# Graph attention without mask tiles: maximum over rescaled counts, two of three units over PSUM, first maximum taken in the update

## The chip, the cores and the metric

The kernel runs on one core of one Trainium2 chip. Its time is the device time of one execution in microseconds (us): before the change 2420.61 us, the median of three runs (2420.12 to 2431.34). All arithmetic of the part looked at here is float32; a table of edge counts is stored in fp8.

Five engines work side by side and meet at semaphores: TensorE (PE in the profile, its weight loads PEld), VectorE (DVE), ScalarE (ACT), GpSimd (POOL) and the sync engine (SP), which issues transfers. TensorE, and nothing else, writes matmul results into PSUM; VectorE and ScalarE read and write PSUM and SBUF.

## The reference, cut to what matters

The whole program is four graph layers over 3125 nodes and 50000 edges, each followed by a layer norm. The change touches the end of the third layer and the fourth:

```python
# third layer (gated messages), its end
upd = silu(concat([h, aggr]) @ U1 + c1) @ U2 + c2
x = layernorm(x + (h + upd))                    # h is x
# fourth layer (attention), two heads of 64
h = (feat @ W).reshape(N, 2, 64)
el = sum(h * attn_l, -1);  er = sum(h * attn_r, -1)
e = leaky_relu(el[src] + er[dst], 0.2)
m = segment_max(e, dst)
ee = exp(e - m[dst]);  s = segment_sum(ee, dst);  alpha = ee / s[dst]
out = relu(segment_sum(alpha * h[src], dst) + gat_bias)
x = layernorm(x + relu(out @ lin_W + lin_b))
```

## The kernel before

Nodes are cut into 25 blocks of 125 (`NB`, `P`), and blocks into seven groups of destination blocks (`GROUPS`): six of four blocks (500 columns) and a last one of one block (125 columns). The edges have become a dense table `C` (`counts`): for every source block i and every destination column how many edges there are, times 16 (`C1`), in fp8. Attention is computed densely: every source node against every destination, weighted by the count, so absent edges drop out by a zero.

**Update (`update_nodes`).** A pipeline over the seven groups, steps s = 0 to 8. In step s TensorE does `first_product(s)` (L1580), transposes X and aggr of group s + 1 (L1571), does `second_product(s - 1)` (L1590), transposes the finished X of group s - 2 (L1602) and forms its heads (`heads_of`, L1612). VectorE does `hidden(s)` (L1692), `normalize(s - 1)` (L1681, L1684 and a layer norm shared with ScalarE) and `logits_of(s - 2)`: copy the heads (L1699), multiply them by the attention vectors (L1702) and sum (L1707), which gives el and er. ScalarE does the sigmoid, the copies out of PSUM and the square root and scaling of the layer norm; sigmoid and square root need different function tables, so each step has two table loads. GpSimd does nothing after its constants.

**Attention (`attention`).** A unit is one source block i against one destination group for one head: 50 units for each group, 350 in all, in the order that `group_steps` gives; step s of group g is its unit s. For each unit:

- the argument of the exponential is made in one of two ways. Even units: `leak` (VectorE, L2131) into the tile `leaky` in SBUF. Odd units: `high` (ScalarE, relu, L1997) into one of two PSUM tiles `pz`, onto which TensorE adds a low part (`add_low`, L1894);
- `exp` on ScalarE (L2009 from SBUF, L2006 from PSUM) into one of four tiles `e`;
- `weigh` on VectorE, one step later: min with 1, times the count (L2141), into one of six tiles `w`;
- `product` on TensorE, two steps later (L1900), accumulating numerator and denominator in PSUM.

TensorE takes its orders in the order written: in step s first `add_low` of unit s + 2, then `product` of unit s - 2.

The maximum m of a group needs the largest el among the sources that have an edge. ScalarE makes a mask tile of C, `mask` (L1976), hugely negative where there is no edge; VectorE folds it in, `take_best` (L2097, two heads, so two instructions for each source block, each waiting for the one before), and after 25 blocks TensorE transposes the result (L1871), VectorE reduces it (`take_top`, L2107 and eleven short operations after it) and TensorE spreads it over rows (L1883). For group g + 1 this goes on inside the steps of group g (`mask_at`); for the first group it stands alone ahead of the steps. GpSimd subtracts one of these rows from the other for each head (`apart`, L1844, 14 times in all); `high` reads the difference.

## Time and profile before

| what | value |
|---|---|
| median of three runs | 2420.61 us |
| the profiled execution | 2424.47 us |
| its span, first to last instruction | 2422.7 us |
| mean granted clock of TensorE | 0.931 of full speed |
| busy share PE / DVE / ACT / POOL | 84% / 65% / 50% / 35% |
| update, TensorE's first to VectorE's last instruction | 1682.4 to 1798.3 us |
| attention | 1799.7 us to the end |

The shares of the busy time are averages over very different layers. The changed part begins at about 1675 us and is less than a third of the span, so its stretches are what is read. Lines are those of the kernel before; start times count from the first instruction.

### The profile page before, as it was taken

What the parts mean: (1) busy time and instruction counts of PE and PEld (TensorE: products, weight loads), DVE (VectorE), ACT (ScalarE), POOL (GpSimd) and SP (SyncE); (2) the same over time, 40 slices, a digit from 0 to 9 for tenths busy, and PEclk for the clock granted to TensorE, in tenths of its full rate; (3) what the DMA queues carried; (4) which work ended last, traced back from release to release, by engine and by line L of the source; (5) the groups of instructions that cost most, each with busy time, mean ns of one, the idle gap of its engine ahead of it and who ended that gap; (6) DMA issues with size and microseconds to landing.
All of it is one profiled execution on the core that took longest, in us unless ns stands there. A gap on an engine that the chain in (4) does not pass through costs nothing. (4 is left out here: it accounts for less than half of the span.)

```text
span 2422.7 us, 36760 instructions
## 1 busy us (share of the span) xinstructions
PE 2037.5 (84%) x9303; PEld 1140.0 (47%) x9304; DVE 1567.1 (65%) x3808; ACT 1211.0 (50%) x1924; POOL 843.8 (35%) x901
## 2 busy tenths in 40 slices
PE   4777779999999997599999999996954767877797
PEld 2333435555555454477777777774641222222224
DVE  6999832311121233477777777774478999999996
ACT  2489812322222222355555454552545778778786
POOL 3677800011121223577777777773000000000000
PEclk8999789999999999799999999998976999899997
DMA  5300010010000010233333333333000000000000
GB/s 179 110 1 1 1 28 2 5 3 1 6 2 1 6 27 21 76 106 103 102 106 103 101 102 103 99 103 58 1 6 1 1 1 9 9 1 9 9 1 21
DMA packets 130493, 98.42 MB, mean 41 GB/s; under 512 B 77115, under 2 KB 115598, under 8 KB 130098
## 3 DMA queue, kind: packets, MB, share of 16 engines
q0 software_dynamic: 22848, 70.61, 10.4%
q1 hardware_dynamic: 103942, 22.74, 5.1%
q10 hardware_dynamic: 3564, 3.40, 0.4%
q8 instruction: 64, 1.05, 0.2%
q14 instruction: 75, 0.61, 0.1%
HBM read 89.41 MB, written 20.03 MB: 45 GB/s over the span
## 5 line engine op out<-in xcount | busy, mean ns | idle before, releaser
L1005 PE MATMUL cv_py<-counts,part 125*128 125x500 fp8e4 (+1 forms) x2800 | 536.4, 353 | 0.7 <-ACT cv_W L1119 0.7
L1355 POOL DMA_INDIRECT gm_hs<-table,gm_slot x416 | 450.0, 1082 | 182.7 <-issue 100.8
L1900 PE MATMUL at_pn<-at_w,heads 125*65 125x500 f32 (+1 forms) x700 | 349.2, 609 | 105.4 <-DVE at_w L2141 104.9
L1387 PE MATMUL gm_pg<-gm_W,gm_hid 128*128 128x256 f32 x1664 | 388.5, 387 | 0.0
L1005 PEld LDWEIGHTS cv_py<-counts,part 125*128 125x128 f16 x2800 | 257.8, 98 | 274.0 <-issue 5.2
L1387 PEld LDWEIGHTS gm_pg<-gm_W,gm_hid 128*128 128x128 f32 x1664 | 308.7, 190 | 82.6 <-issue 44.6
L1420 ACT ACTIVATE gm_high<-gm_gate 128x1024 f16<-128x1024 f32 x104 | 109.9, 1057 | 261.4 <-DVE gm_gate L1455 261.4
L779 PE MATMUL cs_acc<-cs_oh_k,cs_oh_s 128*125 128x500 bf16 x547 | 172.2, 436 | 70.9 <-DVE cs_oh_k L732 39.6
L2141 DVE SCALAR_TENSOR_TENSOR at_w<-at_e,counts 125x500 f32<-125x500 f32 (+1 forms) x350 | 212.4, 624 | 13.6 <-ACT at_e L2006 11.6
L2097 DVE SCALAR_TENSOR_TENSOR at_best<-at_masks,logit,at_best 125x500 f32<-125x500 f32 (+1 forms) x336 | 212.1, 676 | 0.8 <-ACT at_masks L1976 0.8
L1461 DVE SCALAR_TENSOR_TENSOR gm_low<-gm_gate,gm_high 128x1024 f16<-128x1024 f32 x104 | 127.5, 1226 | 125.2 <-ACT gm_high L1420 116.7
L1472 DVE SCALAR_TENSOR_TENSOR aggr<-gm_pa,aggr 125x256 f32 x416 | 175.5, 422 | 45.1 <-DVE aggr L1472 0.5
L1900 PEld LDWEIGHTS at_pn<-at_w,heads 125*65 125x65 f32 x700 | 82.5, 149 | 242.2 <-DVE at_w L2141 197.3
L1107 POOL TENSOR_TENSOR cv_work<-cv_work,row_gamma 125x1024 f32<-125x1024 f32 (+1 forms) x21 | 44.4, 2113 | 394.1 <-ACT cv_work L1145 394.1
L732 DVE TENSOR_SCALAR cs_oh_k<-cs_iota,slot_key 128x500 bf16<-128x500 int16 x547 | 181.4, 351 | 0.0
L1142 ACT ACTIVATE cv_rs<-cv_mv,cv_eps 125x4 f32<-125x4 f32 (+1 forms) x35 | 10.4, 297 | 324.5 <-DVE cv_mv L1195 324.5
L700 POOL TENSOR_SCALAR cs_oh_s<-cs_iota_lane,slot_lane 128x128 bf16<-128x128 int16 x136 | 145.1, 1073 | 52.5 <-PE cs_acc L779 49.8
L1216 DVE SCALAR_TENSOR_TENSOR cv_a<-cv_po,dinv,row_b 125x256 f32<-125x256 f32 x75 | 31.3, 477 | 196.6 <-PE cv_po L972 196.6
L779 PEld LDWEIGHTS cs_acc<-cs_oh_k,cs_oh_s 128*125 128x125 bf16 x547 | 79.0, 145 | 158.0 <-issue 126.7
L1844 POOL TENSOR_TENSOR at_apart<-at_rows 125x500 f32<-125x500 f32 (+1 forms) x14 | 18.8, 1340 | 362.8 <-ACT at_rows L1985 362.8
L1373 PE MATMUL gm_ph<-gm_attr_t,gm_W 64*128 64x256 f32 x832 | 119.9, 407 | 28.6 <-DVE gm_b2p L1442 22.6
L2009 ACT ACTIVATE at_e<-at_leaky,at_el_low 125x500 f32<-125x500 f32 (+1 forms) x175 | 115.7, 661 | 54.1 <-DVE at_w L2141 53.3
(315 smaller groups left out, 3085.5 us busy)
## 6 DMA issues: line engine op xcount, KB each, us to landing
gm_attr_t<-attr_t SPq DMA_DIRECT2D x416, 32.0 KB
attr_t<-in_edge_attr_t POOLq DMA_DIRECT2D x1, 12500.0 KB, 43.5
edge_all<-pairs SPq DMA_DIRECT2D x416, 1.0 KB, 1.6
gm_hs<-table,gm_slot POOLq DMA_INDIRECT x416
X<-in_x ACTq DMA_DIRECT2D x5, 625.0 KB
table<-X SPq DMA_DIRECT2D x6, 500.0 KB
out<-at_y POOLq DMA_DIRECT2D x6, 500.0 KB, 8.2
pairs<-nat SPq DMA_DIRECT2D x1, 768.0 KB
```

The source lines that it names most:

```text
L700: g.tensor_scalar(oh_s[:, t % RING, :], iota_lane[:], tab["slot_lane"][:, t:t + 1], None, ALU.is_equal).then_inc(narrow, 1)
L732: v.tensor_scalar(oh_k[:, r, :], iota[:], tab["slot_key"][:, t:t + 1], None, ALU.is_equal).then_inc(onehot, 1)
L779: nc.tensor.matmul(acc[0:P, bass.ds(banks[t % (3 * BLOCK)], 1), 0:W * NB].rearrange("p a n -> p (a n)"), oh_s[:, t % RING, 0:P], oh_k[:, t ...
L1005: m = nc.tensor.matmul(py[:, (L * NG + g) % 2, h, 0:k * P], part[:, i, h * 128:(h + 1) * 128], C[:, i, s0 * P:(s0 + k) * P], start=first a ...
L1355: p.indirect_dma_start(out=hs[:, q, j, :], out_offset=None, in_=dram["table"], in_offset=bass.IndirectOffsetOnAxis(ap=slot[:, q, j:j + 1], ...
L1373: m = nc.tensor.matmul(ph[:, r, i, :], W1[half, i * 128:(i + 1) * 128], attr_t[half, q, :], start=True, stop=True)
L1387: m = nc.tensor.matmul(pg[:, j, :], hid[:, q, j % 2, i, j // 2 * ET:(j // 2 + 1) * ET], W2[:, i, :], start=False, stop=False, skip_group_c ...
L1461: v.scalar_tensor_tensor(low[:, q, :, :], msg[:, q, :, :], 64.0, high[:, q, :, :], ALU.mult, ALU.subtract).then_inc(lowd, 1)
L1472: v.scalar_tensor_tensor(s, pa[:, q, j, :], 1.0 / 128, s, ALU.mult, ALU.add).then_inc(added, 1)
L1900: nc.tensor.matmul(pn[:, n % 2, 0:k * P], H[:, i, n % 2, :], w[:, u % WB, 0:k * P], start=first, stop=last).then_inc(used, 1)
L2097: ins = v.scalar_tensor_tensor(b, t, logit[:, 0, i, h:h + 1], b, ALU.min, ALU.max)
L2141: v.scalar_tensor_tensor(w[:, u % WB, 0:k * P], e[:, q, 0:k * P], 1.0, C[:, i, s0 * P:(s0 + k) * P], ALU.min, ALU.mult).then_inc(weighed, 1)
```

## The change

The maximum no longer uses masks. In the update each el is turned into a `level` between 0.5 and 15.5: el times 7.5 over a bound on |el|, plus 8. The bound is the square root of 1.01 times 256 times the squared norm of the vector that gives el. A count is 16 or more where there is an edge and 0 where there is none, so min(count, level) is the level or zero, and `take_best` reads the counts themselves. `take_top` turns the best level back with the bound, in three operations where four stood.

el and er come out of TensorE: W times the attention vectors is put as four more columns beside W in `W3`, and `heads_of` has two more matmuls of four columns for each block. VectorE's multiplication and sum go, two copies and two short operations stay. The sum x2 + bias is prepared by GpSimd as x + bias/2 (`shifted`), so that `normalize` has one operation where two stood.

`take_best` of the first group goes into the update: in step s for the source blocks of group s - 3, ahead of `normalize`, and what is left behind the last step.

Two of three attention units go over PSUM (`in_psum`) where one of two did; `high` of a unit is still issued behind `exp` three units before it.

```diff
+REACH, MID = C1 / 2 - 0.5, C1 / 2
+SLACK = 2e-6
...
+                p.wait_ge(halved, 1)
+                for g, (s0, k) in enumerate(GROUPS):
+                    need(p, taken, g - 1)
+                    p.tensor_tensor(shifted[:, g % 2, 0:k, :], X[:, s0:s0 + k, :], half_c2[:].broadcast_to((P, k, D)),
+                                    ALU.add).then_inc(shiftd, 1)
...
                     for j in range(k):
                         for i in range(2):
-                            m = nc.tensor.matmul(pt[0:P, 2, j * 128:(j + 1) * 128], xt[:, i, j * P:(j + 1) * P], W3[:, i, :],
-                                                 start=i == 0, stop=i == 1)
+                            nc.tensor.matmul(pt[0:P, 2, j * 128:(j + 1) * 128], xt[:, i, j * P:(j + 1) * P],
+                                             W3[:, i, 0:128], start=i == 0, stop=i == 1)
+                        for i in range(2):
+                            m = nc.tensor.matmul(pt[0:P, 3, j * 4:(j + 1) * 4], xt[:, i, j * P:(j + 1) * P],
+                                                 W3[:, i, 128:132], start=i == 0, stop=i == 1)
...
+                    if s == 0:
+                        a.wait_ge(summed_w, 1)
+                        a.activation(bound[:, 0, :], po[:, 0, 0:2], ACT.Sqrt, bias=tiny[:], scale=D * 1.01).then_inc(bounded, 1)
...
-                    v.tensor_tensor(z[:, 0:k, :], po[:, 0:k, :],
-                                    c2[:].rearrange("p (a f) -> p a f", a=1).broadcast_to((P, k, D)), ALU.add).then_inc(taken, 1)
+                    v.wait_ge(shiftd, g + 1)
+                    v.scalar_tensor_tensor(z[:, 0:k, :], shifted[:, g % 2, 0:k, :], 2.0, po[:, 0:k, :], ALU.mult,
+                                           ALU.add).then_inc(taken, 1)
                     v.wait_ge(taken, g + 1)
-                    link(v.scalar_tensor_tensor(z[:, 0:k, :], X[:, s0:s0 + k, :], 2.0, z[:, 0:k, :], ALU.mult, ALU.add))
...
-                    for i in range(2):
-                        m = v.tensor_tensor(prod[:, i, 0:k, :], pt[0:P, 2, 0:k * 128].rearrange("p (k d) -> p k d", d=128),
-                                            al[:, i:i + 1, :].broadcast_to((P, k, 128)), ALU.mult)
-                    m.then_inc(heads_out, 1)
+                    v.tensor_copy(logit[:, :, s0:s0 + k, :].rearrange("p i k h -> p k i h"),
+                                  pt[0:P, 3, 0:k * 4].rearrange("p (k i h) -> p k i h", i=2, h=2)).then_inc(heads_out, 1)
                     v.wait_ge(heads_out, g + 1)
-                    for i in range(2):
-                        link(v.tensor_reduce(tab["logit"][:, i, s0:s0 + k, :],
...
+                    for h in range(2):
+                        m = v.tensor_scalar(level[:, s0:s0 + k, h], logit[:, 0, s0:s0 + k, h], per[:, h:h + 1], MID,
+                                            ALU.mult, ALU.add)
+                    m.then_inc(leveled, 1)
...
                 for s in range(NG + 2):
                     if s < NG:
                         hidden(s)
...
+                    for i in blocks_at(s - 1):
+                        v.wait_ge(leveled, s - 2)
+                        take_best(i)
                     if 0 <= s - 1 < NG:
                         normalize(s - 1)
                     if s >= 2:
                         logits_of(s - 2)
+                for i in blocks_at(NG + 1):
+                    v.wait_ge(leveled, NG)
+                    take_best(i)
...
         def in_psum(u):
 
-            return u % 2 == 1
-
-        def mask_at(s):
+            return u % 3 != 0
...
-                    if u < 4:
+                    if u < 3:
                         a.wait_ge(pz_begun, 2)
                     else:
-                        a.wait_ge(exps, u - 3)
+                        a.wait_ge(exps, u - 2)
...
-                            for i_ in mask_at(s):
-                                mask(g + 1, i_)
...
-                        t = masks[:, u % EB, 0:k * P]
+                        t = C[:, i, s0 * P:(s0 + k) * P]
...
-                for i in range(NB):
-                    take_best(0, i)
                 take_top(0)
-                for u in range(0, AHEAD, 2):
+                for u in range(0, AHEAD, 3):
                     leak(u)
```

How the instructions stand now is shown at three places. First VectorE, from the last steps of the update to the first maximum of the attention (un_ and at_ are the tiles of the two parts). Before:

```order
L1699 COPY heads<-un_pt 125x8x64
L1702 TENSOR_TENSOR un_prod<-un_pt,un_al 125x512 x2
L1707 TENSOR_REDUCE logit<-un_prod 125x8 x2
L1699 COPY heads<-un_pt 125x2x64
L1702 TENSOR_TENSOR un_prod<-un_pt,un_al 125x128 x2
L1707 TENSOR_REDUCE logit<-un_prod 125x2 x2
L2080 TENSOR_SCALAR at_el_low<-logit 125x50
L2081 TENSOR_SCALAR at_el_rest<-logit 125x50
L2094 TENSOR_SCALAR at_best<-at_masks,logit 125x500 x2
L2097 SCALAR_TENSOR_TENSOR at_best<-at_masks,logit,at_best 125x500 x48
L2107 TENSOR_REDUCE at_top<-at_prow 125x2x4
```

And now, from step 7's levels on:

```order
L1755 TENSOR_SCALAR level<-logit,un_per 125x4 x2
L1719 SCALAR_TENSOR_TENSOR best<-counts,level,best 125x500 x8
L1749 COPY heads<-un_pt 125x2x64
L1751 COPY logit<-un_pt 125x2x2
L1755 TENSOR_SCALAR level<-logit,un_per 125x1 x2
L1719 SCALAR_TENSOR_TENSOR best<-counts,level,best 125x500 x2
L2140 TENSOR_SCALAR at_el_low<-logit 125x50
L2141 TENSOR_SCALAR at_el_rest<-logit 125x50
L2142 SCALAR_TENSOR_TENSOR at_er_off<-bound,logit 125x50
L2168 TENSOR_REDUCE at_top<-at_prow 125x2x4
```

The 50 operations ahead of `at_top` are gone from the attention; their last ten stand at the update's end, behind the levels of group 5 and of group 6.

Second TensorE in step 4 of the update, from the transposes of aggr to the next step. Before:

```order
L1571 MATMUL un_pt<-un_eye,aggr 128x125 x8
L1590 MATMUL un_po<-un_U,un_hid 125x256 x8
L1602 MATMUL un_pt<-un_eye,X 128x125 x8
L1612 MATMUL un_pt<-un_W,un_xt 125x128 x8
L1580 MATMUL un_ph<-un_cat,un_U 128x500 x8
```

And now, as far as the second block of the heads (the pairs of 128 and 4 columns go on for four blocks):

```order
L1595 MATMUL un_pt<-un_eye,aggr 128x125 x8
L1615 MATMUL un_po<-un_U,un_hid 125x256 x8
L1627 MATMUL un_pt<-un_eye,X 128x125 x8
L1637 MATMUL un_pt<-un_W,un_xt 125x128 x2
L1640 MATMUL un_pt<-un_W,un_xt 125x4 x2
L1637 MATMUL un_pt<-un_W,un_xt 125x128 x2
```

Eight matmuls of four columns stand between the transposes and the next step, in every step that has four blocks.

Third ScalarE inside the steps of the first attention group. Before:

```order
L2006 ACTIVATE at_e<-at_pz,at_el_low 125x500
L1976 ACTIVATE at_masks<-counts,at_minus_half 125x500
L2009 ACTIVATE at_e<-at_leaky,at_el_low 125x500
L1997 ACTIVATE at_pz<-at_apart,at_el_rest 125x500
L2006 ACTIVATE at_e<-at_pz,at_el_low 125x500
```

And now:

```order
L2073 ACTIVATE at_e<-at_leaky,at_el_low 125x500
L2070 ACTIVATE at_e<-at_pz,at_el_low 125x500
L2061 ACTIVATE at_pz<-at_apart,at_el_rest 125x500
L2070 ACTIVATE at_e<-at_pz,at_el_low 125x500
L2061 ACTIVATE at_pz<-at_apart,at_el_rest 125x500
```

The masks are gone, and two of three `at_e` read `at_pz`, each with an `at_pz` behind it.

## Rows read from the trace of the kernel before

**Rows 1.** the page's chain that ended last, shares of the span by line.

```profile
DVE at_w L2141 5%; DVE at_best L2097 5%; DVE at_leaky L2131 2%; PE at_pn L1900 2%; PE at_pz L1894 0%; ACT at_e L2009 0%; ACT at_e L2006 0%; DVE at_st L2211 0%; DVE at_z L2209 0%; PE at_prow L1883 0%; DVE at_z L2205 0%; DVE at_top L2107 0%; ACT at_pz L1997 0%; ACT at_y L2066 0%; DVE at_o L2198 0%
```

**Rows 2.** windows: stretch, length, busy us of PE, PEld, DVE, ACT, POOL; PEclk.

```profile
1743.60:1759.40 15.80, 14.72 (x74) 10.26 (x73) 9.11 (x20) 9.11 (x11) 0.00 (x0) 1.00 0.00 1
...
1774.00:1798.40 24.40, 15.51 (x92) 13.38 (x90) 18.59 (x47) 11.18 (x19) 0.00 (x0) 0.85 0.00 1
...
1804.80:1837.40 32.60, 1.13 (x3) 0.31 (x3) 32.45 (x52) 14.94 (x21) 0.00 (x0) 0.50 0.00 0
...
2022.00:2113.00 91.00, 70.77 (x177) 21.48 (x176) 89.67 (x158) 70.72 (x115) 4.46 (x4) 0.90 0.02 7
...
2086.00:2098.00 12.00, 11.16 (x17) 3.17 (x17) 12.00 (x23) 9.55 (x14) 0.00 (x0) 0.50 0.00 0
...
2296.00:2320.00 24.00, 22.54 (x63) 7.15 (x63) 23.86 (x52) 21.52 (x42) 0.28 (x1) 1.00 0.00 1
```

**Rows 3.** timeline, first us of attention: start, us, engine, work [idle before].

```profile
1806.03 31.28 DVE L2097 SCALAR_TENSOR_TENSOR at_best<-at_masks,logit,at_best 125x500 f32<-125x500 f32 x48
...
1837.37 2.04 PE L1871 MATMUL at_prow<-at_eye,at_best 125*125 125x125 f32 x8 [31.45 <-DVE at_best L2097]
```

**Rows 4.** timeline, one middle stage of the update.

```profile
1755.68 1.23 DVE L1681 TENSOR_TENSOR un_z<-un_po,un_c 125x1024 f32<-125x1024 f32 x1 [3.00 <-PE un_po L1590]
...
1757.58 1.82 PEld L1612 LDWEIGHTS un_pt<-un_W,un_xt 128*125 128x125 f32 x16 [1.32 <-ACT un_xt L1651]
```

**Rows 5.** timeline, the last stages of the update.

```profile
1785.07 2.07 ACT L1499 ACTIVATE X<-un_z,un_nm,un_rs 125x256 f32<-125x256 f32 x4 [0.44 <-DVE un_nm L1492]
...
1789.82 3.78 PE L1612 MATMUL un_pt<-un_W,un_xt 128*125 128x128 f32 x16 [1.08 <-ACT un_xt L1651]
```

**Rows 6.** groups of the update: times, busy us, mean ns, idle before.

```profile
L1702 DVE TENSOR_TENSOR un_prod<-un_pt,un_al 125x512 f32<-125x512 f32 (+1 forms) x14 | 8.2, 624 | 0.0
...
L1707 DVE TENSOR_REDUCE logit<-un_prod 125x8 f32<-125x512 f32 (+1 forms) x14 | 8.8, 629 | 0.5
```

**Rows 7.** groups of one attention group, 91 us: count, busy us, mean ns, idle.

```profile
L2131 DVE SCALAR_TENSOR_TENSOR at_leaky<-at_rows,at_el_rest 125x500 f32<-125x500 f32 x26 | 20.0, 768 | 1.3 <-ACT at_rows L1985 1.2
...
L2006 ACT ACTIVATE at_e<-at_pz,at_el_low 125x500 f32<-125x500 f32 x26 | 17.4, 670 | 6.8 <-DVE at_w L2141 3.8 <-PE at_pz L1894 3.0
...
L1976 ACT ACTIVATE at_masks<-counts,at_minus_half 125x500 f32<-125x500 fp8e4 x25 | 17.5, 699 | 0.0
...
L1997 ACT ACTIVATE at_pz<-at_apart,at_el_rest 125x500 f32<-125x500 f32 x25 | 16.7, 667 | 0.3 <-POOL at_apart L1844 0.3
...
L1894 PE MATMUL at_pz<-at_low_row,at_ones 3*125 3x500 bf16 x25 | 11.2, 449 | 0.0
```

**Rows 8.** timeline of DVE in the attention.

```profile
2074.33 1.38 DVE L2097 SCALAR_TENSOR_TENSOR at_best<-at_masks,logit,at_best 125x500 f32<-125x500 f32 x2
...
2075.63 0.67 DVE L2141 SCALAR_TENSOR_TENSOR at_w<-at_e,counts 125x500 f32<-125x500 f32 x1
...
2076.22 0.73 DVE L2131 SCALAR_TENSOR_TENSOR at_leaky<-at_rows,at_el_rest 125x500 f32<-125x500 f32 x1
...
2076.87 0.67 DVE L2141 SCALAR_TENSOR_TENSOR at_w<-at_e,counts 125x500 f32<-125x500 f32 x1
```

**Rows 9.** waits of the same 91 us: engine, line, awaited: us, times, longest.

```profile
ACT at_e L2006 <- PE at_pz L1894: 3.0, 4, 1.4
```

**Rows 10.** the page's groups of two DVE operations of one shape.

```profile
L1472 DVE SCALAR_TENSOR_TENSOR aggr<-gm_pa,aggr 125x256 f32 x416 | 175.5, 422 | 45.1 <-DVE aggr L1472 0.5
...
L1216 DVE SCALAR_TENSOR_TENSOR cv_a<-cv_po,dinv,row_b 125x256 f32<-125x256 f32 x75 | 31.3, 477 | 196.6 <-PE cv_po L972 196.6
```

**Rows 11.** timeline, GpSimd beside DVE, a layer and an attention group.

```profile
908.73 2.34 POOL L1107 TENSOR_TENSOR cv_work<-cv_work,row_gamma 125x1024 f32<-125x1024 f32 x1 [17.33 <-ACT cv_work L1145]
...
2061.27 1.33 POOL L1844 TENSOR_TENSOR at_apart<-at_rows 125x500 f32<-125x500 f32 x1 [38.03 <-ACT at_rows L1985]
...
2061.41 1.72 DVE L2131 SCALAR_TENSOR_TENSOR at_leaky<-at_rows,at_el_rest 125x500 f32<-125x500 f32 x1
```

143 lines of the change are left out of this document (90 added, 53 removed).

## The prediction

> **What bounds the kernel now.** I read the chain that ended last first. In the part that changes it names VectorE's `at_w`, `at_best` and `at_leaky` ahead of any line of TensorE or ScalarE [rows 1]. Then the windows by stage, since three different things bound there [rows 2]. In a middle step of the update (the 15.8 us from 1743.6) TensorE is busy 14.72 us at full clock, VectorE and ScalarE 9.11 us each: TensorE sets the step. From 1774 to 1798.4, the last steps, no engine is full: there the hand-over from layer norm to transposes to heads sets the time. From 1804.8 to 1837.4 VectorE works alone, 32.45 of 32.6 us. In a full attention group (91 us from 2022) VectorE is busy 89.67 us, ScalarE 70.72, TensorE 70.77 at a granted clock of 0.90. In the sixth group, whose successor has one block only, VectorE (23.86 of 24 us), TensorE (22.54) and ScalarE (21.52) are close together. So time saved on VectorE counts in five groups nearly in full, in the sixth in part.
>
> **First maximum, out of the attention's start.** 50 operations leave; 48 of them take 31.28 us, and TensorE sits idle for 31.45 us ahead of the transposes because of them [rows 3]. That gap goes; what is late next is the transfer that both engines wait for already, so no more can be gained than this. `take_top` has one short operation less; VectorE's first fold of the next group no longer waits for a mask, against which a second `high` now stands ahead of the first exponential. I take these together as -1. Term 1: **-32.3** (-31 to -33.5).
>
> **Logits out of TensorE.** Each four-block step gets 16 more weight loads and short matmuls (8 matmuls, each recorded twice). The loads of the 128-column ones take 1.82 us for 16, 0.114 each, and the matmuls go at the same pace [rows 4]. With four columns the matmul itself is next to nothing and the load should set the pace: 16 x 0.114 = 1.8 us for each step. If the loads hid altogether it would be 0, if each cost what a record costs at the lower clock (3.78/16 = 0.24 [rows 5]) 3.8. Steps 2 to 5 are TensorE's, so four times 1.8. Term 2: **+7.3** (0 to 15). The Trainium skill (TensorE: Matmul & The Clock Gate, LDWEIGHTS) has a load cost its column count divided by 1.2 in ns, whatever the matmul behind it does; that would be 104 ns for 125 columns, an estimate of 1.7 us a step, and it speaks against reading four extra columns as free.
>
> **Folds inside the update.** A fold of one block is two dependent operations. In the attention such a pair starts 1.30 us ahead of the next work, an `at_w` takes 0.59 and an `at_leaky` 0.65 from start to start [rows 8]. Does reading fp8 make it quicker? `at_w` reads the counts and is 0.06 shorter, but it also has a constant where the fold has a scalar for each partition; two operations of one shape elsewhere, both float32, differ alike: 422 ns with a constant, 477 with a scalar for each partition [rows 10]. So I keep 1.30 (at 1.18 everything with 50 folds would be 3 us cheaper). Four blocks are 5.2 us. In a middle step VectorE waits 3.00 us for TensorE ahead of `normalize` [rows 4]; the folds fill this and push the norm by 2.2 us, of which the single operation that replaces two gives 1.2 back. ScalarE and TensorE have more than that to spare, so steps 3 and 4 stay TensorE's.
>
> The tail has no such cover. From the times of rows 5: step 5 is short, so about 2.1 us of its folds reach `hidden(6)`. Ahead of `normalize(5)` stand 5.2 us more, less 1.2 for the merged operation: the scaling of X at 1785.07 comes 6.1 us later. The heads of group 5 (1789.82, at half clock, 3.78 us) then take twice as many records, +3.8. The folds of step 7 fall into that wait. Behind the heads come the folds of group 5's blocks, 5.2, and of the last one, 1.3. Against this stand the multiplications and sums of the last two groups: full ones cost (624 + 629 ns) x 2 = 2.5 us [rows 6], the small pair I estimate at 1, less 0.6 for copies and levels: -2.9. Sum 6.1 + 3.8 + 5.2 + 1.3 - 2.9. Term 3: **+13.5**. Below it lies +3 (only the last 6.5 us exposed, less 2.9), above it +20: VectorE is busy 18.59 of the tail's 24.4 us [rows 2], and gets 26 folds of 0.65, 16.9 us.
>
> The shift on GpSimd is 1024 columns with two inputs, 2.34 us in the layer before [rows 11]. It is let go by the `normalize` two groups before, so it runs beside the statistics of the norm and is due a step later. It costs nothing; that the square root is called once more in step 0 falls into ScalarE's wait for TensorE there. What GpSimd can do to VectorE the rows show: beside a GpSimd operation of 1.33 us an `at_leaky` took 1.72 instead of 0.73 us [rows 8, 11]. The Trainium skill (SBUF — State Buffer, Who interferes with whom) says that a VectorE instruction with two SBUF inputs and a GpSimd instruction that reads SBUF shut each other out for a whole instruction; the row agrees. The folds are such instructions, so it is a rival below.
>
> **Two of three units over PSUM.** In groups 0 to 5 there are 300 units. VectorE's leaks fall from 150 to 100: 50 x 0.65 = 32.5 us; the six `take_top` lose 0.2 each, 1.2. ScalarE loses 17.5 us of masks for each full group and gets 8.3 more `high` of 0.667 (5.6) [rows 7]: 70.7 - 17.5 + 5.6 = 58.8 us. TensorE gets 8.3 more of 0.449 us: 74.5 us. VectorE needs 91 - 5.4 = 85.6 us and stays the bound of the mean. It does not everywhere: in the last nine steps of each group there are no folds, a step is 0.59 + 0.22 = 0.8 us of VectorE there, less than ScalarE's exponential and two thirds of a `high` (1.1 us). I take back 1.3 us for each of five groups, 6.5. In the sixth group ScalarE and TensorE stand at the bound: I take back 3 of its 5.4. In the seventh, of one block, the extra low parts lie on TensorE's chain: 8 x 0.449 at most, +2. Term 4: -33.7 + 6.5 + 3 + 2 = **-22.2** (-33.7 to -8).
>
> **Sum.** -32.3 + 7.3 + 13.5 - 22.2 = -33.7. The profiled execution took 2424.5 us, 1.8 more than its span and 3.9 more than the median, so 2390.8 for it and **2387** for the median of runs.
>
> **Rivals.**
> - *All hidden.* The short matmuls and most folds of the tail cost little and VectorE bounds all of the loop: -32.3 + 2 + 5 - 33.7 = -59, 2362. For it: VectorE 89.67 of 91 us. Against it: the tail's folds wait for levels that come last.
> - *The loop's gain is lost to TensorE.* From 2086 to 2098, behind VectorE's work on z, TensorE runs at 0.50, half clock, and is busy 11.16 of 12 us [rows 2]. With more low parts in such stretches the saved leaks turn into VectorE's waits for exponentials; term 4 is -8, the sum -19.5, 2401.
> - *The shift on GpSimd meets the folds.* Five steps have both; 5 x 2.34 = 11.7 us if all meet and all count: 2399. Against it: the release behind `normalize` puts them apart.
> - *The tail's folds are dearer than the start's.* Terms 2 and 3 both at their upper ends, 15 + 20, and term 4 at -13: -10, 2410, no change.
> - *Slower: the two PSUM tiles become the bound.* `high` of a unit waits for the exponential just issued, then TensorE adds the low part behind its products, then the exponential: 3.0 us in 4 waits of a group now, 0.75 each, at most 1.4 [rows 9]. All 33 PSUM units of a group with w us each make ScalarE 58.8 + 33w. It decides above w = 0.8 (85.6 us), eats the loop's gain at w = 1.0 (91 us); at the longest wait seen, 1.4, a full group takes 105 us and the sixth 35 us more than now: -11.5 + 5 x 14 + 35 = +93, 2514. Against it: all but four of 26 were free of it.
>
> **Chances.** Forecast 0.5, all hidden 0.15, lost to TensorE 0.2, GpSimd 0.05, dear tail 0.06, slower 0.04. The range 2364 to 2408 runs from just above the case with all hidden to just below the dear tail; it leaves out the slower case, the dear tail and the better half of the all-hidden one, about 0.17. 0.5% (12 us, about what a measurement of this kernel can tell from no change) puts the border of faster at 2408.5: faster 0.87, same 0.08, slower 0.05.
>
> **What would show it.** In the profile after: transposes of the first maximum about 1 us behind the last transfer; 1.7 to 1.9 us more TensorE in a middle step; the update's last VectorE operation 19 to 23 us later than 1798; folds still 1.30 us a pair; a full group 86 to 88 us, with more of VectorE's waits on ScalarE at its end. Wrong would be: `at_e` waiting for `at_pz` often, VectorE folds of 3 us beside GpSimd, or a step of the update over 19 us.

## The result

| | before | changed |
|---|---|---|
| median of runs on one chip | 2424.73 us (2420.12 to 2431.34, 4 runs) | 2394.27 us (2390.94 to 2396.26, 4 runs) |
| ratio, 95% interval | 1 | 0.9873 (0.985 to 0.9896) |
| span of the profiled execution | 2422.7 us | 2394.5 us |
| granted clock of TensorE, mean | 0.931 | 0.937 |

The change makes the kernel 1.27% faster, 30.5 us by the medians. The prediction had 2387 us (2364 to 2408). The time lies 7 us above the forecast: 4 of them because the kernel before ran at 2424.7 here and not at 2420.6, so that the forecast gain of 33.7 us and the measured 30.5 us are 3 apart. One execution on record ran in a slower state (experiment 12: 2994 us at a mean granted clock of 0.649); it is in no ratio, and without it that kernel's median is 2358.1 instead of 2360.4 us.

By the profiles the kernel falls into three stretches:

| stretch | before | changed | difference | forecast |
|---|---|---|---|---|
| start to the update's first TensorE instruction (code unchanged) | 1682.4 | 1690.5 | +8.1 | 0 |
| from there to the update's last VectorE instruction | 115.9 | 134.8 | +18.9 | +20.8 (terms 2, 3) |
| from there to the end | 624.4 | 569.2 | -55.1 | -54.5 (terms 1, 4) |

The page of the changed kernel: busy time of each engine, the chain that ended last by line, and three of the costliest groups of instructions (busy us, mean ns of one, idle time ahead and its releaser).

```profile
PE 2071.0 (86%) x9465; PEld 1160.4 (48%) x9466; DVE 1519.1 (63%) x3738; ACT 1165.4 (49%) x1810; POOL 879.5 (37%) x909
...
PE at_pn L1971 5%; DVE best L2158 2%; DVE at_w L2201 2%; PE at_pz L1965 1%; ACT at_e L2070 1%; POOL at_apart L1915 0%; DVE at_leaky L2191 0%; PE at_shared L2035 0%; PE at_prow L1954 0%; DVE at_st L2269 0%; ACT at_e L2073 0%; ACT at_pz L2061 0%; DVE at_z L2267 0%; DVE at_z L2263 0%; DVE at_top L2168 0%
...
L2201 DVE SCALAR_TENSOR_TENSOR at_w<-at_e,counts 125x500 f32<-125x500 f32 (+1 forms) x350 | 210.6, 621 | 30.4 <-ACT at_e L2070 16.8
...
L2070 ACT ACTIVATE at_e<-at_pz,at_el_low 125x500 f32<-125x500 f32 (+1 forms) x233 | 145.1, 623 | 84.6 <-PE at_pz L1965 52.1
L2158 DVE SCALAR_TENSOR_TENSOR best<-counts,level,best 125x500 f32<-125x500 fp8e4 (+1 forms) x288 | 184.8, 681 | 0.0
```

Against [rows 1] the chain has changed its engine: TensorE's product now leads with 5%, where VectorE's lines led. That is a hint, not a proof, since a chain follows one path among several that are nearly as long; the windows below show that VectorE still is the fullest engine in a full group (85.85 of 88.20 us). ScalarE waits 52.1 us in all for the low parts that TensorE adds, the number to watch when more units go over PSUM.

The attention's start, TensorE (start us, duration us, instruction, in brackets the idle time ahead and what ended it):

```profile
1831.83 1.11 PE L1933 MATMUL at_pz<-at_zeros,at_ones 3*125 3x512 bf16 x2 [12.35 <-DMA at_LW<-in_L_gnn_lin_W]
1832.87 2.04 PE L1942 MATMUL at_prow<-at_eye,best 125*125 125x125 f32 x8
```

And VectorE there:

```profile
1831.81 0.19 DVE L2140 TENSOR_SCALAR at_el_low<-logit 125x50 f32<-125x50 f32 x1 [6.56 <-DMA at_LW<-in_L_gnn_lin_W]
1835.02 1.20 DVE L2168 TENSOR_REDUCE at_top<-at_prow 125x8 f32<-125x1000 f32 x1 [2.55 <-PE at_prow L1942]
...
1846.58 0.68 DVE L2201 SCALAR_TENSOR_TENSOR at_w<-at_e,counts 125x500 f32<-125x500 f32 x1 [1.46 <-ACT at_e L2073]
```

The transposes of the first maximum come 1.06 us behind the first operation that the transfer lets go, where [rows 3] had 31.28 us of folds. From `at_el_low` to the first `at_w` it is 14.8 us; before it was 47.8.

The update, by ScalarE's scaling of X (one row for each group from the third on; the distance of two starts is the length of a step):

```profile
1755.33 2.07 ACT L1499 ACTIVATE X<-un_z,un_nm,un_rs 125x256 f32<-125x256 f32 x4 [0.44 <-DVE un_nm L1492]
1773.42 2.07 ACT L1499 ACTIVATE X<-un_z,un_nm,un_rs 125x256 f32<-125x256 f32 x4 [0.44 <-DVE un_nm L1492]
1790.98 2.07 ACT L1499 ACTIVATE X<-un_z,un_nm,un_rs 125x256 f32<-125x256 f32 x4 [0.44 <-DVE un_nm L1492]
1804.58 2.07 ACT L1499 ACTIVATE X<-un_z,un_nm,un_rs 125x256 f32<-125x256 f32 x4 [0.44 <-DVE un_nm L1492]
1812.71 0.60 ACT L1499 ACTIVATE X<-un_z,un_nm,un_rs 125x256 f32<-125x256 f32 x1 [0.43 <-DVE un_nm L1492]
```

TensorE in such a step (the first four of the 128-column records, the 4-column ones behind them, and the next block):

```profile
1769.43 0.70 PE L1637 MATMUL un_pt<-un_W,un_xt 128*125 128x128 f32 x4 [1.08 <-ACT un_xt L1685]
1769.97 0.50 PE L1640 MATMUL un_pt<-un_W,un_xt 128*125 128x4 f32 x4
1770.33 0.68 PE L1637 MATMUL un_pt<-un_W,un_xt 128*125 128x128 f32 x4
```

A block now takes 0.9 us (1769.43 to 1770.33) where 16 records took 2.01 us for four blocks [rows 4]. VectorE, folds and the waits of the last steps:

```profile
1795.03 0.60 DVE L1742 SCALAR_TENSOR_TENSOR un_hid<-un_ph,un_c,un_sg 128x125 f32<-128x125 f32 x2 [3.00 <-ACT un_sg L1679]
1795.55 5.28 DVE L1719 SCALAR_TENSOR_TENSOR best<-counts,level,best 125x500 f32<-125x500 fp8e4 x8
1800.74 1.21 DVE L1732 SCALAR_TENSOR_TENSOR un_z<-un_shifted,un_po 125x1024 f32<-125x1024 f32 x1
...
1816.69 0.69 DVE L1749 COPY heads<-un_pt 125x512 f32<-125x512 f32 x1 [4.01 <-PE un_pt L1640]
1817.90 5.29 DVE L1719 SCALAR_TENSOR_TENSOR best<-counts,level,best 125x500 f32<-125x500 fp8e4 x8
...
1823.86 1.39 DVE L1719 SCALAR_TENSOR_TENSOR best<-counts,level,best 125x500 f32<-125x500 fp8e4 x2
```

Eight folds take 5.2 us from start to start (1795.55 to 1800.74), 1.30 a pair, as they did over float32 masks: the fp8 source makes nothing quicker.

### The profile page after: what moved, and what is told of

The parts are those of the page before. It is cut to its first block and busy times, and to the rows that moved or that the text cites. A ratio compares the mean times of both kernels' runs of the same rounds, so it can differ in the third digit from the quotient of the medians.

```text
span 2394.5 us, 36818 instructions
## 1 busy us (share of the span) xinstructions
PE 2071.0 (86%) x9465; PEld 1160.4 (48%) x9466; DVE 1519.1 (63%) x3738; ACT 1165.4 (49%) x1810; POOL 879.5 (37%) x909
## 3 DMA queue, kind: packets, MB, share of 16 engines
q0 software_dynamic: 22848, 70.61, 10.4%
## 5 line engine op out<-in xcount | busy, mean ns | idle before, releaser
L1355 POOL DMA_INDIRECT gm_hs<-table,gm_slot x416 | 460.2, 1106 | 182.7 <-issue 100.8
L1971 PE MATMUL at_pn<-at_w,heads 125*65 125x500 f32 (+1 forms) x700 | 351.7, 608 | 59.6 <-DVE at_w L2201 57.9
L779 PE MATMUL cs_acc<-cs_oh_k,cs_oh_s 128*125 128x500 bf16 x547 | 166.9, 424 | 75.5 <-DVE cs_oh_k L732 39.9
L2070 ACT ACTIVATE at_e<-at_pz,at_el_low 125x500 f32<-125x500 f32 (+1 forms) x233 | 145.1, 623 | 84.6 <-PE at_pz L1965 52.1
L2158 DVE SCALAR_TENSOR_TENSOR best<-counts,level,best 125x500 f32<-125x500 fp8e4 (+1 forms) x288 | 184.8, 681 | 0.0
L700 POOL TENSOR_SCALAR cs_oh_s<-cs_iota_lane,slot_lane 128x128 bf16<-128x128 int16 x136 | 158.3, 1171 | 39.4 <-PE cs_acc L779 36.8
L1142 ACT ACTIVATE cv_rs<-cv_mv,cv_eps 125x4 f32<-125x4 f32 (+1 forms) x35 | 10.4, 297 | 325.3 <-DVE cv_mv L1195 325.3
L2061 ACT ACTIVATE at_pz<-at_apart,at_el_rest 125x500 f32<-125x500 f32 (+1 forms) x233 | 148.4, 637 | 26.4 <-POOL at_apart L1915 4.4
```

Of the source, the lines that this page charges most:

```text
L700: g.tensor_scalar(oh_s[:, t % RING, :], iota_lane[:], tab["slot_lane"][:, t:t + 1], None, ALU.is_equal).then_inc(narrow, 1)
L779: nc.tensor.matmul(acc[0:P, bass.ds(banks[t % (3 * BLOCK)], 1), 0:W * NB].rearrange("p a n -> p (a n)"), oh_s[:, t % RING, 0:P], oh_k[:, t ...
L1355: p.indirect_dma_start(out=hs[:, q, j, :], out_offset=None, in_=dram["table"], in_offset=bass.IndirectOffsetOnAxis(ap=slot[:, q, j:j + 1], ...
L1971: nc.tensor.matmul(pn[:, n % 2, 0:k * P], H[:, i, n % 2, :], w[:, u % WB, 0:k * P], start=first, stop=last).then_inc(used, 1)
L2061: a.activation(pz[:, in_psum_until(u) % 2, 0:k * P], apart[:, n % 2, 0:k * P], ACT.Relu, bias=el_rest[:, i, h:h + 1]).then_inc(high_done, 1)
L2070: ins = a.activation(e[:, q, 0:k * P], pz[:, in_psum_until(u) % 2, 0:k * P], ACT.Exp, bias=el_low[:, i, h:h + 1])
```

## The experiments

Twelve kernels were run, each timed beside the kernel before on the same chip. The table holds them all; *update* and *start* are the two lengths named above (first TensorE to last VectorE instruction of the update; the attention's first VectorE instruction to its first `at_w`), *rest* goes from that `at_w` to the end of the span.

| kernel | median us | ratio to before (95%) | update | start | rest |
|---|---|---|---|---|---|
| before | 2424.7 | 1 | 115.9 | 47.8 | 570.1 |
| changed | 2394.3 | 0.9873 (0.985 to 0.9896) | 134.8 | 14.8 | 547.9 |
| 1 one of two units over PSUM | 2404.3 | 0.9921 (0.9908 to 0.9934) | 134.8 | 14.2 | 564.1 |
| 2 before, two of three | 2428.1 | 1.0017 (1.0002 to 1.0032) | 117.3 | 47.8 | 571.8 |
| 3 heads and logits in one matmul | 2382.7 | 0.9828 (0.9816 to 0.9841) | 126.5 | 14.8 | 549.0 |
| 4 last folds behind the norm | 2383.9 | 0.9846 (0.9831 to 0.9862) | 130.5 | 14.8 | 548.5 |
| 5 folds at the attention's start | 2410.5 | 0.9946 (0.9929 to 0.9963) | 118.9 | 46.5 | 548.4 |
| 6 no shift on GpSimd | 2396.2 | 0.9883 (0.9866 to 0.99) | 138.4 | 14.8 | 548.2 |
| 7 one of two at the end only | 2384.5 | 0.9834 (0.9817 to 0.985) | 134.8 | 14.8 | 544.4 |
| 8 three of four in groups 0 to 4 | 2393.0 | 0.987 (0.9854 to 0.9887) | 136.2 | 14.8 | 550.8 |
| 9 late wait for the transfers | 2390.9 | 0.9851 (0.9832 to 0.987) | 134.8 | 14.8 | 548.3 |
| 10 combined | 2372.5 | 0.9785 (0.9762 to 0.9807) | 126.4 | 14.8 | 545.1 |
| 11 changed, once more | 2395.9 | 0.9868 (0.9849 to 0.9887) | 134.8 | 14.8 | 553.4 |
| 12 combined, folds in the waits | 2360.4 | 0.9738 (0.9714 to 0.9762) | 120.4 | 14.8 | 537.4 |

Of six profiles with the changed kernel's update five have 134.8 us and one 136.2 (experiment 8), and the start repeats to 0.1 us where its code is the same. The rest varies by some 5 us for code that is the same (547.9 to 553.4 in seven kernels with the changed kernel's attention loop). The 1.4 us of experiment 8 lie ahead of the update's first scaling of X, 35.3 us behind the update's start instead of 33.9, and go with TensorE's granted clock there: 0.83 in the mean instead of 0.90. Experiments 10 (35.1 us at 0.84), 6 (36.2 at 0.85) and 2 (36.7 at 0.83, against 34.9 at 0.91 before) had the lower clock too, and what they show of the update is read with that in mind.

### Which part of term 4 is the split, and which the masks (1 and 2)

Experiment 1 takes the split back and keeps all else:

```diff
         def in_psum(u):
-            return u % 3 != 0
+            return u % 2 == 1
```

with the counts, the PSUM waits and the start of the units to match.

> The changed kernel with one of two units over PSUM again; all else of the change stays. Theory (the sum of the prediction, term 4): VectorE bounds the full attention groups, so the 50 leaks that come back cost 22 us, a full group goes from 84.2 us back to 90 (a leak of 0.65 us for each of 8.3 units), 2416 us against 2394 for the changed kernel, and the last group (55.6 us from the sixth group's copy of num to the seventh's) returns to about 51. Rival, the gain of the loop comes from masks that left ScalarE and not from the split: a full group stays below 87 us and the time below 2403.

Experiment 2 makes this one edit, the other way round, in the kernel before.

> The kernel before with nothing but two of three units over PSUM; masks, folds and logits as they were. Theory: the gain of the split is VectorE's and needs nothing else of the change: ScalarE stands at 70.8 us of a 91 us group, gets 5.6 more and stays under VectorE's 84.5, so a full group takes 85 to 86 us and the whole 20 to 24 us less than before (2425), about 2402. Rival: with 17.5 us of masks still on ScalarE, its exponentials come late for VectorE in the stretches without folds, a full group takes 88 us or more and the gain is 10 us or less, 2415.

Neither came as expected. Without the split the full groups did go back to 89.7 us each, as the theory had it, but undoing the split cost 10 us by the medians and 16.2 by the rest of the profile (10.7 against the changed kernel's second profile, experiment 11), not 22, as the end of the kernel became shorter; and in the kernel before the split brought nothing at all (+3.2 us by the medians, +1.7 by the rest). The four kernels make a square. The columns go from one copy of `num` in the middle of a group to the next; the first column starts at the first `at_w`, "full" holds four groups:

| masks, split | to the first copy | four full | sixth | seventh | end | rest |
|---|---|---|---|---|---|---|
| masks, one of two (before) | 50.6 | 359.6 | 78.4 | 51.3 | 30.2 | 570.1 |
| masks, two of three (2) | 49.1 | 351.7 | 82.7 | 58.2 | 30.1 | 571.8 |
| none, one of two (1) | 50.6 | 358.7 | 78.0 | 46.8 | 30.0 | 564.1 |
| none, two of three (changed) | 48.6 | 337.0 | 76.7 | 55.6 | 30.2 | 547.9 |

In the full groups the split is worth 7.9 us with masks and 21.7 without; the masks are worth 0.9 with one of two and 14.7 with two of three. In the full groups the masks alone bring nothing and the split alone a third of what it brings without them; most of the gain is in the pair. The sizes are less certain than the pattern: in the ten profiles with two of three and no masks there, the four full groups took 336.8 to 342.8 us, so the split's 21.7 can be 16. Counted from the second copy of `num` in each group the square is 362.4, 359.3, 361.5 and 344.8 us: the split brings 3.1 with masks and 16.7 without, the masks 0.9 and 14.5. The windows of one full group (the third of these periods) show why. Before, and then experiment 1:

```profile
core 0: us, PE busy (x) PEld busy (x) DVE busy (x) ACT busy (x) POOL busy (x), PEclk, DMA share, GB/s
...
2080.70:2172.10 91.40, 74.19 (x179) 22.97 (x179) 90.07 (x158) 70.31 (x116) 4.46 (x3) 0.87 0.02 6
```

```profile
2066.00:2156.70 90.70, 69.05 (x178) 20.99 (x177) 89.40 (x157) 56.17 (x90) 5.04 (x3) 0.94 0.02 6
```

Experiment 2, and the changed kernel:

```profile
2077.50:2166.50 89.00, 72.81 (x185) 22.22 (x185) 83.91 (x150) 77.99 (x124) 4.87 (x3) 0.92 0.02 7
```

```profile
2061.30:2149.50 88.20, 75.35 (x188) 23.52 (x187) 85.85 (x150) 64.17 (x99) 5.46 (x3) 0.90 0.02 7
```

With one of two, VectorE is full with or without masks (90.07 of 91.40, 89.40 of 90.70): the 14 us that ScalarE saves do not matter. With two of three and masks VectorE's work does fall, to 83.91 us, but the group stays at 89.0: ScalarE is busy 77.99 of it, and its waits reach VectorE. The waits of VectorE in experiment 2, over four full groups (us in all, times, longest):

```profile
DVE at_best L2109 <- ACT at_masks L1985: 5.7, 6, 1.3
DVE at_best L2106 <- ACT at_masks L1985: 3.6, 3, 1.3
DVE at_w L2154 <- ACT at_e L2018: 1.6, 2, 0.9
DVE at_leaky L2144 <- ACT at_rows L1994: 1.3, 1, 1.3
DVE at_w L2154 <- ACT at_e L2015: 1.2, 2, 1.0
```

The folds themselves wait for masks that ScalarE is late with, 9.3 us, where the split gains 13.8 us less than without masks. In the changed kernel the same table over its four groups holds 1.3 us for a leak and 1.6 for `at_w`, nothing for a fold. So the 84.5 us that I took from VectorE's busy time were a lower bound and not the time: here ScalarE, busy 88% of a group, held up VectorE, busy 94% of it.

### The end of the kernel (7)

The square shows the other sign in the last 85 us: the split cost the seventh period 6.9 us with masks and 8.8 without. Experiment 7 returns to one of two from the sixth group's second half on; these are 75 of 350 units (the expectation miscounts them).

```diff
-            return u % 3 != 0
+            return (u % 2 == 1) if u >= 11 * NB else (u % 3 != 0)
```

> The changed kernel with one of two units over PSUM in the sixth group's second half and the seventh group (100 of 700 units), two of three elsewhere. The run with one of two everywhere had 46.8 us there instead of 55.6. Theory: at the end, where VectorE has no folds, each low part through PSUM lengthens the chain ScalarE, TensorE, ScalarE, and the split there cost 8.8 us: 46.8 to 48 us, the whole 8 us less, 2386. Rival, the 46.8 us came from the groups before that ran later against one another and not from the split in this stretch: over 52 us, 2391 or more.

The whole became 9.8 us faster (2384.5), a little more than the theory's 8; but the seventh period took 51.5 us, which is neither the theory's 46.8 to 48 nor the rival's 52 and more. The sixth took 72.9 instead of 76.7 and the end 28.7 instead of 30.2, together 153.1 against 162.5. (Six other profiles of the changed loop have 73.7 to 76.7, 56.2 to 57.4 and 30.2 to 31.0 in these three, so the seventh period's gain is the firm one.) What the split costs there is VectorE's wait for exponentials: over the sixth and the seventh period 18.3 us in the changed kernel, 3.5 in experiment 1 and 9.9 in this one. (The rest in the table fell by 3.5 only, as the four full groups took 342.8 us for 337.0; experiment 11, the changed kernel itself, has 342.8 too.) The 46.8 of experiment 1 was not reached in this period, and the rows say why:

```profile
2303.70:2355.20 51.50, 48.20 (x156) 22.13 (x155) 41.47 (x118) 36.73 (x91) 2.44 (x3) 0.80 0.04 11
```

```profile
2325.60:2372.30 46.70, 42.07 (x156) 18.81 (x155) 41.83 (x119) 36.30 (x90) 2.68 (x3) 0.93 0.04 12
```

```profile
2308.80:2364.30 55.50, 48.33 (x165) 21.81 (x164) 37.94 (x111) 43.27 (x99) 2.22 (x3) 0.88 0.04 11
```

The first is experiment 7, the second experiment 1, the third the changed kernel, in which ScalarE has 43.27 us to do instead of 36.73. The same 156 records take TensorE 48.20 us at a mean granted clock of 0.80 and 42.07 at 0.93. TensorE is the fullest engine of this stretch, and how much of it falls on half clock (1.2 GHz) differs between runs of like code: about 20.6 of 51.5 us in experiment 7, 6.5 of 46.7 in experiment 1, by the two means; in experiment 12 the same period had 0.96 and took 45.3 us. So the clock accounts for the 5 us that are missing; why it fell in the one and not in the other stays open.

### More units over PSUM (8)

```diff
-            return u % 3 != 0
+            return (u % 4 != 0) if u < 10 * NB else (u % 3 != 0)
```

> The changed kernel with three of four units over PSUM in groups 0 to 4 (two of three in the last two); where three follow one another, the third's high is issued two units ahead instead of three. Theory: VectorE sets the full groups, 4.2 leaks fewer each are 2.7 us, ScalarE gets 2.8 us more (66 of 81): 81.5 us a group instead of 84.2, the whole 11 to 13 us less, 2382. Rival, ScalarE's waits for TensorE's low parts (9.6 us in a group now) grow with the shorter lead and reach VectorE, as in the kernel before with two of three: 84 us or more a group, no gain or a loss, 2394 to 2405.

The rival holds. Four full groups took 337.2 us against 337.0, the median is 2393.0. In the third period VectorE is busy 84.14 of 87.60 us, and ScalarE's wait for TensorE grew from 32.6 to 49.3 us over the four groups:

```profile
DVE at_w L2211 <- ACT at_e L2077: 6.4, 7, 1.6
...
DVE at_w L2211 <- ACT at_e L2080: 2.0, 4, 0.7
...
ACT at_e L2077 <- PE at_pz L1969: 49.3, 29, 4.5
```

VectorE now waits 8.4 us for exponentials (1.6 in the changed kernel), so 6.8 us more, where 17 leaks fewer save an estimated 11 us (17 x 0.65). Two changes are in this run, fewer leaks and a third `high` that is issued only two units ahead; it does not tell them apart. As it stands, three of four brings nothing over two of three with two PSUM tiles.

### The short matmuls (3)

```diff
-                            nc.tensor.matmul(pt[0:P, 2, j * 128:(j + 1) * 128], xt[...], W3[:, i, 0:128], ...)
-                        for i in range(2):
-                            m = nc.tensor.matmul(pt[0:P, 3, j * 4:(j + 1) * 4], xt[...], W3[:, i, 128:132], ...)
+                            m = nc.tensor.matmul(pt[0:P, 2 + j // 2, j % 2 * 256:j % 2 * 256 + 132],
+                                                 xt[...], W3[:, i, :], ...)
```

> The changed kernel with the four logit columns read in the same matmul as the 128 of the heads, 132 columns in all, two blocks to a PSUM bank; the 4-column matmuls and their weight loads go. Theory (terms 2 and 3): a middle step of the update goes from 17.6 back to 15.9 us, four times 1.7, and the last two groups' heads get 3.3 us and about 0.8 us shorter, 11 us in all: last VectorE operation of the update 123 to 125 us behind its first TensorE operation instead of 134.8, 2383 us. Rival, the short matmuls were cheap and the folds made the step long: the step stays at 17 us or more and under 4 us are gained.

```profile
1771.21 2.06 PE L1637 MATMUL un_pt<-un_W,un_xt 128*125 128x132 f32 x16 [1.08 <-ACT un_xt L1682]
```

The 132-column records take 2.06 us for 16, against 2.01 with 128 columns. Each middle step became 1.7 us shorter, as expected, but the whole update 8.3 and not 11: in the tail VectorE came in the way (below). 2382.7 us, 11.6 less than the changed kernel, of which the update explains 8.3.

### The folds (5, 4)

Experiment 5 moves the 50 folds back to the attention's start, still against the levels, with no masks.

```diff
-                    for i in blocks_at(s - 1):
-                        v.wait_ge(leveled, s - 2)
-                        take_best(i)
...
+                for i in range(NB):
+                    take_best(0, i)
                 take_top(0)
```

> The changed kernel with the 50 folds of the first group back at the attention's start, against the levels (no masks); the short logit matmuls, the levels and the rest stay in the update. Theory (terms 1 and 3): the start takes 31 us longer (48 folds of 0.65), 14.8 becomes 46 from the first operation of the attention's VectorE to its first at_w, and the update gets 12 to 13 us shorter (the folds' part of term 3 without the merged operation's gain: 5.2 on the path to normalize(5), 2.1 at hidden(6), 6.5 behind the heads), 122 us instead of 134.8; in all 18 to 20 us more, 2413. Rival, the folds are hidden in the update nearly to the last (only the last 6.5 us show): the update 128 us, 2418.

The start took 31.7 us more, the update 15.9 less where 12 to 13 were expected; the median is 16.2 above the changed kernel's, just what the two leave. The scaling of X in it:

```profile
1762.07 2.08 ACT L1499 ACTIVATE X<-un_z,un_nm,un_rs 125x256 f32<-125x256 f32 x4 [0.44 <-DVE un_nm L1492]
1778.36 2.07 ACT L1499 ACTIVATE X<-un_z,un_nm,un_rs 125x256 f32<-125x256 f32 x4 [0.44 <-DVE un_nm L1492]
1789.29 2.07 ACT L1499 ACTIVATE X<-un_z,un_nm,un_rs 125x256 f32<-125x256 f32 x4 [0.44 <-DVE un_nm L1492]
```

From such rows, the lengths of the steps between the scalings of groups 1 to 6:

| kernel | 1 to 2 | 2 to 3 | 3 to 4 | 4 to 5 | 5 to 6 | behind 6 |
|---|---|---|---|---|---|---|
| before | 15.8 | 15.8 | 14.5 | 9.7 | 5.6 | 7.7 |
| 5, no folds | 17.6 | 17.6 | 16.3 | 10.9 | 5.1 | 5.8 |
| changed | 19.0 | 18.1 | 17.6 | 13.6 | 8.1 | 12.5 |
| 3, merged matmul | 17.3 | 16.4 | 15.9 | 13.6 | 8.1 | 9.5 |
| 4, folds behind the norm | 19.0 | 18.1 | 17.6 | 8.4 | 8.0 | 13.7 |

The second row against the first is the short matmuls in the first four steps: 1.75 us in each of three, 1.2 in the fourth (behind them the kernel without folds is quicker, since VectorE has less to do than before). The third against the second is the folds: 1.5, 0.5, 1.3, then 2.7, 3.0 and 6.7. In the last two TensorE's granted clock differs as well: 0.50 in the changed kernel, 1.00 in experiment 5, so these 9.7 us are the folds with what the clock adds. So folds in a middle step are not hidden, although VectorE waits 3.00 us there [rows 4]: four of them take 5.2 us, and the wait held 3.0.

Experiment 4 moves only the order in the last three steps.

```diff
-                    for i in blocks_at(s - 1): ...
+                    if s < 6:
+                        for i in blocks_at(s - 1): ...
                     if 0 <= s - 1 < NG:
                         normalize(s - 1)
+                    if s >= 6:
+                        for i in blocks_at(s - 1): ...
```

> The changed kernel with the folds of the update's last three steps placed behind the norm of the step instead of ahead of it. Theory (term 3): four folds, 5.2 us, stand on the path to the last full group's heads, and behind the norm they fall into VectorE's wait for TensorE and ScalarE: the scaling of X of the sixth group 5.2 us earlier, the update 4 to 5 us shorter (130 us instead of 134.8), 2390 us. Rival, VectorE is full in the tail anyway (27 folds of 0.65 us and the norms), so the order of its work changes nothing: under 1 us.

```profile
1786.76 2.07 ACT L1499 ACTIVATE X<-un_z,un_nm,un_rs 125x256 f32<-125x256 f32 x4 [0.44 <-DVE un_nm L1492]
```

The scaling of group 5 stands 108.8 us behind the update's start instead of 114.1, as expected (5.2), and 4.3 of them reach the end of the update. The median moved by 10.4 us, more than the 4.3; this kernel's executions ran from 2379.9 to 2392.3, and its code ahead of the update came 12.5 us sooner in the profile than the changed kernel's. Only the 4.3 is the order's.

### GpSimd's shift (6)

```diff
-                for g, (s0, k) in enumerate(GROUPS): ...            # GpSimd's x + bias/2
...
-                    v.scalar_tensor_tensor(z[...], shifted[...], 2.0, po[...], ALU.mult, ALU.add)
+                    v.tensor_tensor(z[...], po[...], c2..., ALU.add)
+                    link(v.scalar_tensor_tensor(z[...], X[...], 2.0, z[...], ALU.mult, ALU.add))
```

> The changed kernel without GpSimd's x + bias/2: VectorE adds the bias and the doubled x in two operations again. Theory (term 3): GpSimd's work costs nothing and the merged operation is worth 1.2 us of VectorE on the path in each of the last two full groups' norms and less in the middle steps, which TensorE sets: the update gets 2 to 4 us longer (137 to 139 us). Rival (GpSimd's shift shuts VectorE's folds out): without it the folds go quicker and the update becomes up to 11 us shorter, 124 us.

The update became 3.6 us longer (2.3 by the first scaling, 1.3 in the step of group 5), so the shift pays and does not meet the folds. Not all of the 2.3 is the shift's: this run had the lower clock at the update's start (0.85), and with the changed kernel's own update that came with 1.4 us in experiment 8. That leaves about 1 us there, an estimate, which is also what the kernel before needs more (34.9 against 33.9), and 2.3 in all. It does meet other work. VectorE at the update's start, changed kernel and then this one:

```profile
1690.65 2.92 DVE L1761 TENSOR_TENSOR un_wa<-un_W,un_al 128x256 f32<-128x256 f32 x2
1693.60 0.87 DVE L1763 TENSOR_REDUCE un_W<-un_wa 128x4 f32<-128x256 f32 x2
1694.51 1.29 DVE L1765 TENSOR_TENSOR un_wa_dot<-un_W 128x4 f32<-128x4 f32 x1
```

```profile
1687.04 0.88 DVE L1756 TENSOR_TENSOR un_wa<-un_W,un_al 128x256 f32<-128x256 f32 x2
1687.95 0.87 DVE L1758 TENSOR_REDUCE un_W<-un_wa 128x4 f32<-128x256 f32 x2
1688.86 0.16 DVE L1760 TENSOR_TENSOR un_wa_dot<-un_W 128x4 f32<-128x4 f32 x1
```

In the changed kernel GpSimd's first two shifts run from 1690.82 to 1695.78, and beside them two products with two SBUF inputs take 2.92 us instead of 0.88, and one of four columns 1.29 instead of 0.16. This lies off the path. In the middle steps the shift falls on the statistics, whose inputs are one tile, and these keep their 1.41 us.

### The transfers (9), and the two combined kernels (10, 12)

Experiment 9 lets TensorE and VectorE wait for the three transfers (two biases and the linear layer's weight) in the second group, where they first need them.

> The changed kernel in which TensorE and VectorE wait for the attention's three transfers (two biases and the linear layer's weight) not at the attention's start but where they first use them, in the second group. Theory (term 1: with the folds gone the transfer is late next): TensorE idles 12.35 us ahead of the attention's first matmul and its releaser is the transfer; 6.5 us lie between the update's last VectorE operation and the attention's first. Part of these is the transfer, part the block's end and the constants that GpSimd writes: 6.5 becomes 4 to 5 us, the whole 2 us less. Rival, GpSimd's constants take as long as the transfer: 6.3 to 6.5 us as before, no gain.

```profile
1828.86 1.11 PE L1932 MATMUL at_pz<-at_zeros,at_ones 3*125 3x512 bf16 x2 [8.62 <-POOL at_eye L1909]
```

From the update's last VectorE operation to the attention's first it is 2.8 us instead of 6.6, a larger gain than expected, and what is late then is GpSimd's identity. The medians moved by 3.4 us.

Experiment 10 puts 3, 7 and 9 together with a further order of the tail: the folds of the sixth step behind the copies of the logits, those of the seventh half ahead and half behind them.

> The changed kernel with what the runs pointed to: 132 columns in one matmul for heads and logits (-8.3 us in the update), the folds of the last three steps behind the norm, and in the sixth and seventh step in part or wholly behind the logits' copies (-4.3 or more), one of two units over PSUM at the end (-9) and the late wait for the transfers (0 to -2). Theory: the parts add up but for the tail, where the merged matmul and the folds' place shorten the same waits: the update 122 to 124 us instead of 134.8, from its end to the kernel's 560, the whole 20 to 24 us less than the changed kernel, 2370 to 2374. Rival, VectorE alone sets the tail once both are done: the update 126 us, 2376 or more.

2372.5 us, but by the rival's road in the update: 126.4 us, as with the merged matmul alone. Its first scaling came 1.3 us later, at the lower clock; from there to the end of the update it is 91.3 us against 92.7 in experiment 3, so the new order is worth 1.4 us. In that tail VectorE does not wait for anything long but once:

```profile
1782.32 0.60 DVE L1739 SCALAR_TENSOR_TENSOR un_hid<-un_ph,un_c,un_sg 128x125 f32<-128x125 f32 x2 [3.00 <-ACT un_sg L1676]
...
1787.62 5.28 DVE L1716 SCALAR_TENSOR_TENSOR best<-counts,level,best 125x500 f32<-125x500 fp8e4 x8
```

It is busy 30.0 of the last 34.6 us. An engine as full as this gains little by another order of its work; its waits are what is left. Experiment 12 fills two of them:

```diff
                 for s in range(NG + 2):
+                    folds = blocks_at(s - 1)
+                    early = {5: 3, 6: 2}.get(s, 0)
+                    for i in folds[:early]:
+                        v.wait_ge(leveled, s - 2)
+                        take_best(i)
+                    folds = folds[early:]
                     if s < NG:
                         hidden(s)
```

> The combined version with five of the folds moved ahead of VectorE's wait for ScalarE's sigmoid: three in the fifth step (where VectorE waits 4.49 us for it) and two in the sixth (3.00 us). In the combined version VectorE is busy 30 of the update's last 34.6 us. Theory: VectorE alone sets the tail, so folds that fill its wait in the sixth step shorten the update by 2.6 us, those of the fifth by up to 1.5 more: 122.5 to 124 us instead of 126.4, 2369 us. Rival: ScalarE and TensorE (sigmoid, second product, norm) set the tail and the waits only move behind the folds: 126 us, 2372.5.

```profile
1760.44 3.99 DVE L1716 SCALAR_TENSOR_TENSOR best<-counts,level,best 125x500 f32<-125x500 fp8e4 x6
1764.90 1.38 DVE L1739 SCALAR_TENSOR_TENSOR un_hid<-un_ph,un_c,un_sg 128x500 f32<-128x500 f32 x2 [0.47 <-ACT un_sg L1676]
...
1773.28 2.69 DVE L1716 SCALAR_TENSOR_TENSOR best<-counts,level,best 125x500 f32<-125x500 fp8e4 x4
1776.02 0.60 DVE L1739 SCALAR_TENSOR_TENSOR un_hid<-un_ph,un_c,un_sg 128x125 f32<-128x125 f32 x2
```

The waits of 4.49 and 3.00 us for the sigmoid are 0.47 and nothing, and the update takes 120.4 us, 6.0 less. Of these 1.3 lie ahead of the first scaling and go with the clock (0.90 instead of 0.84); behind it 86.5 us stand against 91.3, so the folds' place is worth 4.8 us, somewhat more than the theory's best of 3.9. The whole takes 2360.4 us, ratio 0.9738 (0.9714 to 0.9762). It is the fastest of all, 2.6% below the kernel before and twice the gain of the change. 4.8 us of the 12 against experiment 10 are the folds; 5.7 lie in the seventh period, where the clock was 0.96 instead of 0.83 (45.3 against 51.0 us), and aren't this edit's, nor is the 1.3.

### The drift ahead of the change (11)

> The changed kernel once more, word for word, beside the others on one chip. Its first profile had the update's first TensorE operation at 1690.5 us, 8 later than the kernel before, though the code ahead of it is the same. Theory (it is spread between executions): this profile has it between 1678 and 1690, the update 134.8 and from its end to the kernel's 569 to 570, as before; the median 2390 to 2396. Rival (the change's tiles move something in memory): again 1688 or later.

The theory missed its band: the update began at 1691.5 us and the rest took 553.4. The profiled execution was the slowest of its five (2403.3 us; the others 2390.6 to 2398.6). Of the ten other kernels with the changed kernel's tiles nine began the update between 1678.0 and 1686.9 us, experiment 9 at 1691.2. So the 8 us appear and disappear with the tiles in place, and a fixed cost of their layout is unlikely; but the changed kernel itself showed it in both of its profiles, so that it is noise is not shown either. For the gain it matters little: the two comparisons of the changed kernel give 0.9873 and 0.9868.

## Why the prediction came right, and where its steps did not

**Term 1, the first maximum out of the start.** Forecast -32.3, measured -33.0 (47.8 to 14.8 us), and experiment 5 gives 31.7 for the folds alone. What was late next was the transfer, as said; experiment 9 shows that 3.7 us of it could have gone as well.

**Terms 2 and 3 together.** Forecast +20.8, measured +18.9. At the forecast's own stations: to the scaling of X of group 5 it had 13.4 (7.3 and 6.1), measured 11.5 (102.7 to 114.1 us behind the update's start); from there to the copy of these heads 3.8, measured 3.5 (8.6 us to 12.1: the copy starts at 1793.63 before and 1816.69 now); from the copy to the end 3.6, measured 3.9 (4.7 to 8.6). So the miss lies in the steps ahead of the tail.

**Term 2, the short matmuls.** Forecast +7.3 for four steps. The price of a step was right, 1.75 us for 1.8, the number of steps was not: by the table it is three steps in full (5.2) and 1.2 in the fourth, which I had counted in full. The pace: the next block's 128-column records start 0.87 us after the last block's (1770.33 to 1771.20), eight records at 0.11 each, and four columns are no cheaper than 128. The Trainium skill (TensorE: Matmul & The Clock Gate, LDWEIGHTS) has a load cost its columns divided by 1.2 in ns, 104 ns for 125, an estimate of 1.7 us a step; the trace has 1.75.

**Term 3, the folds.** Forecast +13.5; less the 5.2 of three steps of short matmuls, 13.7 of the update's 18.9 us are left for it, but its parts were off against each other. The step that failed is the cover in the middle: "the folds fill this and push the norm by 2.2 us", and ScalarE and TensorE were to have more than that to spare. They had not: the steps to the scalings of groups 2, 3 and 4 grew by 1.5, 0.5 and 1.3 us, 3.3 in all, where only 2.1 of step 5 were forecast. Up to the scaling of group 5 the folds cost 6.1 us by experiment 5, where 7.3 stood in the sum (2.1 and 5.2). "The folds of step 7 fall into that wait" held: they are done before the last `normalize`, and VectorE still waits 4.01 us for the heads (1816.69). Experiment 5 prices all folds at 15.9 for a forecast of 13.8, with the half clock of the tail in it; experiment 3 gets 3.1 us of short matmuls back in that tail, where I had given them 3.8. Folds at 1.30 a pair, and the place in front of `normalize(5)` at 5.2 us (experiment 4), were right.

**The shift at nothing** was right, and its use underrated: some 2.3 us in all where I gave VectorE 1.2 in the tail. The rival in which it meets the folds is refuted.

**Term 4, the split.** Forecast -22.2, measured -22.2 (570.1 to 547.9), but this agreement is partly luck: the second profile of the same kernel has 553.4, which makes it -16.7. By the first, full groups with the start gained 24.6 us where 21.6 were forecast, the sixth 1.7 for 2.6, and the seventh lost 4.3 for 2. The 1.3 us that I gave back at each full group's end did not show: VectorE's waits for exponentials in four groups sum to 1.6 us. The term was also named wrongly. I treated the masks as room on ScalarE which the split needs; the gain needs both. Without them gone the term would be +1.7, and the split alone would have been a slower kernel by 0.2% (0.02 to 0.32). A forecast for the split alone by the same sum, experiment 2's expectation, missed by 20 us and more.

**The rivals.** "All hidden" is out: the tail's folds cost what the terms say. "The loop's gain is lost to TensorE" (term 4 at -8) holds for no full group, but waits of VectorE for exponentials are what the last two groups show (18.3 us) and what came with three of four in experiment 8. The slower case, a wait of 1.0 us or more at each PSUM unit, is out: 52.1 us for 233 exponentials is 0.22 each. One sign that I had named for being wrong did appear, `at_e` waiting often for `at_pz`: over the four full groups 32.6 us in 22 waits, 12.6 in 14 before. It did no harm there, since ScalarE had the room: VectorE's waits for exponentials are the 1.6 us above.

## What to carry to other kernels

When two edits relieve two engines that hand work to each other, don't add their prices: the second engine's busy share sets what the first one's saving is worth, and only the pair of runs with one edit each (here 1 and 2) shows it. A cover for moved work has to be read where the work lands: a wait of 3 us hides 5.2 us of folds only if the engine behind has 2.2 us to spare, and pieces of the work belong into the waits themselves, ahead of the instruction that waits. The best mix of two routes for a unit is not one number for the whole kernel: two of three in the full groups, one of two in the last, where no folds load VectorE. And before a few microseconds between two profiles are put down to an edit, the granted clock of that stretch has to be laid beside them: it made 1.4 us at the update's start and some 5 in the seventh period.

## What the runs showed of the hardware

- A 4-column float32 product behind its own weight load takes as long as a 128-column one at full clock, 0.11 us from record to record (two records for each product); four more columns on a 128-column product add 0.003 us a record (2.06 against 2.01 us for 16).
- VectorE operations with two SBUF inputs waited for a GpSimd operation with two: 2.92 us for 0.88, and 1.29 for 0.16 with four columns; that last one ends at 1695.80, GpSimd's second shift at 1695.78. The Trainium skill (SBUF — State Buffer, Who interferes with whom) has a VectorE instruction with two SBUF inputs contend with a GpSimd instruction that reads SBUF, and calls this an exclusive lock; the rows agree. Operations with one SBUF input kept their time beside GpSimd's shifts, the sums between the two products (0.87 us in both kernels) and the statistics (1.41 us), so it was the pairing and not GpSimd as such that decided.
- The fold from fp8 counts runs at the pace of the fold from float32 masks: 1.30 us a pair in both.
- The seventh period took TensorE from 40.9 to 48.2 us for the same 156 records, as the granted clock was 0.96 or 0.80 in the mean, and the stretch from the update's start to its first scaling 33.9 or 35.3 us for the same code at 0.90 and 0.83.
